# Block 2's MLP one pair later, and the y products of the last block behind its last h2

### What does this kernel compute?

```python
e = jnp.stack([tbl_f[ids[:, f]] for f in range(32)], axis=1)   # 512 x 32 x 256
iu, ju = jnp.triu_indices(32, k=1)
z = jnp.einsum('bnd,bmd->bnm', e, e)[:, iu, ju]                # 512 x 496
h = jnp.concatenate([z, dense_ctx], axis=1)                    # 512 x 512
h = jnp.maximum(h @ W_top1 + b_top1, 0.0)                      # 512 x 512
h = jnp.maximum(h @ W_top2 + b_top2, 0.0)                      # 512 x 256
y = h @ W_top3                                                 # 512 x 1
```

### What does the change do?

Block 2's h1 products go at pairs 49 to 52 rather than 48 to 51, its h2 at pair 54 rather than 53, and its y at pair 55 rather than 54. At the end TensorE takes the h2 of the third and fourth set right behind the last transpose, and the y products of all four sets behind them; before, the y products of sets 0 and 1 stood ahead of h2.

```diff
@@ mlp_stages
     for m in range(N1):
-        at.setdefault(FIRST_PAIR[3] + 4 + m, []).append(("h1", 2, m, 0, 1))
+        at.setdefault(FIRST_PAIR[3] + 5 + m, []).append(("h1", 2, m, 0, 1))
     for m in range(N2):
-        at.setdefault(FIRST_PAIR[3] + 9, []).append(("h2", 2, m))
-    at.setdefault(FIRST_PAIR[3] + 10, []).append(("y", 2))
+        at.setdefault(FIRST_PAIR[3] + 10, []).append(("h2", 2, m))
+    at.setdefault(FIRST_PAIR[3] + 11, []).append(("y", 2))
     return at
@@ the end of TensorE's program
             set_turn(SETS - 2)
             set_turn(SETS - 1)
-            set_y(0)
-            set_y(1)
             set_h2(SETS - 2)
             set_h2(SETS - 1)
-            set_y(SETS - 2)
-            set_y(SETS - 1)
+            for n in range(SETS):
+                set_y(n)
```

### What did one profiled run look like?

One profiled execution on the slowest core, in us unless ns is written; L12 is line 12 of the kernel. 1 busy time (PEld: TensorE's weight loads), 2 busy tenths in 40 slices (PEclk: granted clock), 3 DMA queues, 4 the chain that ended last, 5 costly groups with the idle time before them and its releaser, 6 DMA issues.

```text
span 164.8 us, 7924 instructions
## 1 busy us (share of the span) xinstructions
PE 141.4 (86%) x3214; PEld 119.9 (73%) x3214; DVE 91.4 (55%) x277; ACT 46.5 (28%) x143; POOL 112.5 (68%) x124
## 2 busy tenths in 40 slices
PE   6996996989799895699999694899894799999884
PEld 6995974778598684688988472589662788978673
DVE  3191335369738485186757742377776164746652
ACT  0003010414021540224625411056361220616240
POOL 4777777777777777777777777777777777774000
PEclk9999999999999999999999999599999579999999
DMA  1499579875846734457676544343334333333000
GB/s 43 149 328 326 175 218 334 272 254 178 289 116 177 220 106 124 121 170 219 192 237 192 163 128 114 106 115 116 104 109 135 107 105 113 109 99 99 4 4 4
DMA packets 11300, 25.44 MB, mean 154 GB/s; under 512 B 2958, under 2 KB 4574, under 8 KB 11264
## 3 DMA queue, kind: packets, MB, share of 16 engines
q0 software_dynamic: 5616, 15.34, 30.9%
q10 hardware_dynamic: 4860, 9.14, 17.4%
q1 hardware_dynamic: 788, 0.46, 1.0%
HBM read 24.71 MB, written 0.00 MB: 150 GB/s over the span
## 4 chain that ended last, share of the span: by engine, by line
PE 43%; DMA 26%; POOL 12%; DVE 8%; issue 6%; ACTq 3%; ACT 1%
DMA rows<-tables,idx 24%; POOL rows L402 12%; PE xt_ps L420 10%; PE hot_ps L471 8%; PE gram_ps L435 8%; PE act_ps L501 5%; PE dve_ps L501 3%; PE hot_ps L520 2%; DVE z L328 2%; ACTq L807 2%; DVE z L321 2%; DVE xt L337 2%; DMA z<-z 1%; PE act_ps L578 1%; PE gram_ps L520 1%
## 5 line engine op out<-in xcount | busy, mean ns | idle before, releaser
L402 POOL DMA_INDIRECT rows<-tables,idx x117 | 111.7, 955 | 37.0 <-issue 25.6
L420 PE MATMUL xt_ps<-ident,rows 128*128 128x128 f32 x232 | 41.4, 288 | 11.7 <-DMA rows<-tables,idx 11.5
L420 PEld LDWEIGHTS xt_ps<-ident,rows 128*128 128x128 f32 x232 | 27.3, 145 | 17.9 <-DMA rows<-tables,idx 16.0
L337 DVE COPY xt<-xt_ps 128x512 f32<-128x512 f32 (+1 forms) x32 | 21.8, 682 | 33.4 <-PE xt_ps L420 33.0
L471 PE MATMUL hot_ps<-mask,hot_sb 128*128 128x128 f32 x256 | 35.9, 286 | 3.4 <-ACT hot_xt L844 3.4
L471 PEld LDWEIGHTS hot_ps<-mask,hot_sb 128*128 128x128 f32 x256 | 30.7, 191 | 4.6 <-issue 3.5
L435 PEld LDWEIGHTS gram_ps<-xt 128*32 128x32 f32 x1920 | 21.4, 113 | 12.6 <-issue 9.6
L435 PE MATMUL gram_ps<-xt 128*32 128x32 f32 x1920 | 28.3, 200 | 1.7 <-DVE xt L337 1.5
L348 DVE COPY last_xt<-xt_ps 128x64 f32<-128x64 f32 x28 | 7.7, 274 | 24.2 <-PE xt_ps L420 23.8
L321 ACT COPY z<-gram_ps 32x128 f32<-32x128 f32 (+1 forms) x56 | 19.4, 346 | 5.0 <-PE gram_ps L435 4.2
L321 DVE COPY z<-gram_ps 32x128 f32<-32x128 f32 (+1 forms) x56 | 19.2, 342 | 0.9
(11 more groups left out here) (70 smaller groups left out, 81.2 us busy)
## 6 DMA issues: line engine op xcount, KB each, us to landing
single_rows<-tables SPq DMA_DIRECT2D x320, 1.0 KB
hot_sb<-hot_tables ACTq DMA_DIRECT2D x8, 512.0 KB, 5.0
w_sb<-w ACTq DMA_DIRECT2D x8, 256.0 KB
rows<-tables,idx POOLq DMA_INDIRECT x117
w_packed_sb<-w_packed ACTq DMA_DIRECT2D x5, 256.0 KB
single_rows<-tables ACTq DMA_DIRECT2D x64, 1.0 KB
hot_ids_sb<-hot_ids ACTq DMA_DIRECT2D x2, 256.0 KB, 4.3
w_sb<-w ACTq DMA_DIRECT2D x1, 512.0 KB
```

Source lines behind the costliest of these rows:

```text
L337: return copy(xt[:, bank, :, places].rearrange("p k l q f -> p k (l q f)"), xt_ps[:, bank, :, places].rearrange("p k l r -> p k (l r)"))
L402: pool.indirect_dma_start(rows[:, n % RING, :], None, tables, bass.IndirectOffsetOnAxis(idx[:, fetch:fetch + 1], 0)).then_inc(rows_landed[ ...
L420: last = nc.tensor.transpose(xt_ps[:, fetch // 2 % 2, k, fetch % 2, :], x[:, P * k:P * (k + 1)], ident[:])
```

### What were the times without the change?

| | before |
|---|---|
| time, median of 3 runs | 166.62 us (165.41 to 167.21) |
| the profiled execution's own time | 166.71 us |
| its span, first to last instruction | 164.8 us |
| TensorE matmul busy | 141.4 us (86%) |
| TensorE weight load busy | 119.9 us (73%) |
| GpSimd busy | 112.5 us (68%) |
| VectorE busy | 91.4 us (55%) |
| ScalarE busy | 46.5 us (28%) |
| mean granted TensorE clock | 0.969 |

### Did it help?

The edit saved 0.72% of the run time.

| | before | after |
|---|---|---|
| time, median | 166.63 us (20 runs, 165.41 to 168.91) | 165.48 us (20 runs, 164.53 to 166.40) |
| ratio | | 0.9928, 95% interval 0.9903 to 0.9953 |
| the profiled execution's own time | 166.71 us | 165.76 us |
| its span | 164.8 us | 163.9 us |
| mean granted TensorE clock | 0.969 | 0.948 |

The kernel became 1.15 us faster (0.7%). The page of the kernel after: span, busy times, and the granted clock in tenths over 40 slices of the span.

The account below looks back on a forecast made before the run. The prediction took TensorE's order to bind the kernel, the gathers close behind. From 166.6 us it subtracted 1.8 at the gathers and 0.2 at the end, giving 164.6 us, with a range of 163.8 to 166.1.

Parts of the forecast that it names:

- TensorE's order, with the gathers close behind: Where the change acts, TensorE's order was taken to bind the kernel, and the gathers to be the next limit.
- h1 near 129.0 us: Block 2's first h1 product was to start near 129.0 us, 0.2 later than before, after pair 49's rows landed.
- the wait broken into pieces under a microsecond: The 2.29 us wait for the moved dots was to become idle pieces under a microsecond, filled by transposes and gram.
- the clock up or soon back: With the wait before h1 broken up, the granted clock, 0.50 at 130 to 132 us, should stay up or recover sooner.
- a gather take 2.7 us from issue to use: Fetch 97, issued near 123.0 and used at 125.73 us, gave 2.7 us; by it fetch 99 was to land near 128.2.
- some 3 us ahead by 135 us: With the clock up or sooner back, TensorE was to be about 3 us ahead by 135 us, more than gathers allow.
- The 1.8 us that were forecast behind h1: At fetch 107, landing near 138.25 us with transposes at about 140.04 before, 1.8 us could be gained.
- Everything behind is TensorE's order: Behind fetch 107, TensorE's order and DVE copies hanging on it were to carry the 1.8 us to the end.
- two y products off the path: At the end, two y products leave the path between the last transpose and h2, for 0.18 us.
- a clock that stays low: Case of a clock that falls all the same and stays low to 134 us: only about 0.7 us remains, 165.9 us.

### Why was the prediction right in direction and range, and too large?

The forecast was 164.6 us, 2.0 less than before; the kernel took 165.48, 1.15 less. The main cause of the measured gain is that block 2's MLP (its layers h1, h2 and y) comes one pair later: alone this took 165.30 us (ratio 0.9892, interval 0.9824 to 0.9959), and the new order at the end alone 166.23 (0.9960, 0.9922 to 0.9997). In the profiled executions TensorE gained by it in two places, 1.11 us up to pair 58 if times are set against the gathers: 0.58 at the h1 products, and 0.53 in the order of h2 and y behind them. Of these only 0.34, in the second, repeats in every trace, and by the times neither h1 moved alone (0.9981, 0.9945 to 1.0017) nor h2 and y moved alone (0.9966, 0.9928 to 1.0005) is clear of no change. That the time lies in the range is in part luck: the clock stayed low, and a gain for which the forecast had no term made up some of that.

- **What bounds the kernel.** TensorE's order, with the gathers close behind: this held. From 134 to 150 us TensorE is busy without a break in both kernels. When idle transposes (products that nobody reads) kept the clock up in the changed kernel, it met the gathers at once, with waits of 0.40 and 0.48 us.
- **The step that failed: h1 near 129.0 us, the wait broken into pieces under a microsecond, and so the clock up or soon back.** The forecast let a gather take 2.7 us from issue to use, after a single one. The first gather of pair 49 (a pair is two gathers of 128 rows) took 3.75 us to land, and the chain of waits of the kernel before has gathers of 3.73 and 4.19 us as well. So a wait of 1.34 us was left, the transposes and the gram (the dots of the pair before) that were moved into the wait took 1.63 us at the low clock rather than 0.83 at the full one, and h1 started at 129.87. The clock went to its 1.2 GHz level at 127.3 us and came back at 134.2, as before (127.2 and 134.0). The Trainium skill, "TensorE: Matmul & The Clock Gate", section "Why this matters for your kernels", advises against long idle gaps between bursts of matmuls; here the clock fell behind a wait of 0.86 us and 0.4 us into the one of 1.34, so short waits with little work between them are to be avoided as well.
- **What work in the wait is worth at the low clock.** The forecast had the transposes and the gram in the wait, and a higher clock behind them, put TensorE some 3 us ahead by 135 us. In the trace TensorE resumed at 128.24 us rather than 128.84, but the clock returned no sooner. Work done 0.60 us earlier at half speed is worth 0.30, and TensorE had done the same work, up to the second h1 product and one more pair, at 135.14 us rather than 135.43. Set against gathers that ran 0.17 us later, that is 0.46, and 0.58 at pair 53. With h1 moved alone, the second gather of pair 49 was taken at 129.00 us and TensorE gained nothing (166.12 us, interval 0.9945 to 1.0017).
- **The clock, by itself.** The kernel before with nothing moved, and idle transposes in its waits, had a clock of 1.00 there in its trace and took 165.13 us (interval 0.9879 to 0.9953), 1.5 less. With them the changed kernel took 165.12 us, and pair 58 stood 0.8 us behind the last gather in both. The change and the clock are two ways to about the same time; they do not add up, since in the changed kernel the gathers come next. The 1.8 us that were forecast behind h1 thus hung on the clock, and they too counted on a gather of 2.7 us: with the clock up, the last gather that pair 53 needs was used 3.22 us after its issue (135.40 to 138.62), which leaves 1.28 of the 1.8.
- **"Everything behind is TensorE's order": true, but the order itself became shorter**, and the forecast has no term for that. With h2 behind the sums of the last block's first set (the first layer of 32 samples) and y right ahead of that set's h2, the same list of work takes 9.51 to 9.52 us in four traces, and 9.86 to 10.22 in four with the old places. h2 takes 1.88 rather than 1.98 us, and y with the set's h2 is shorter too. The second set's sums take 1.9 us rather than 2.1 to 2.3, but they took 1.9 with the old places as well when idle transposes kept the clock up. So 0.34 us belong to the order, and for the rest of the 0.53 the cause is open.
- **The end.** 0.18 us were forecast for two y products off the path. The stretch from the last transpose to the last y product went from 2.04 to 1.94 us: the bias products of h2, which partly ran beside the y products, now stand on the path by themselves (0.25 us rather than 0.14).

For a clock that stays low the prediction had 165.9 us, 0.7 less than before. With the 0.34 us of the order, which it missed, that makes 1.0, against 1.15 measured. That the sum comes near shows little, since the gain at h1 is there in one of three profiled executions at the low clock.

### What carries over to other kernels?

Work that was filled into a wait gained half its time here, since the clock fell all the same. Look at the granted clock over the microseconds behind a wait before pricing it, and try idle matmuls there first: here they were worth as much as the whole rearrangement. Price a gather by the spread of its times in the trace, and not by one of them. Where an engine is full, read also what the new neighbours of a moved product cost or save.

### What did the runs show of the hardware?

In the kernel before and the one after, the clock fell behind one idle piece of under a microsecond (0.87 and 0.86 us) and 0.6 and 0.4 us into the next. With h1 moved alone it fell at 127.1 us while TensorE ran transposes, behind a wait of 1.42 us. It came back at 134.0 us in the kernel before and at 134.2 in the one after, though TensorE resumed 0.6 us earlier in the second; in all six traces without the idle transposes it was low for 6.8 us. Idle transposes of 0.11 us each in the waits kept it at 1.00 there.

Gathers took from 2.7 to 4.9 us from issue to landing or use. From the chains of waits, first two of the kernel before, then one of the kernel after:

```profile
99.19 4.19 DMA rows<-tables,idx
...
112.96 3.73 DMA rows<-tables,idx
```

```profile
116.92 4.75 DMA rows<-tables,idx
```

The 3.75 us of pair 49's first gather fell into the time in which ScalarE moved the dots (123.4 to 126.9 us) and SyncE loaded single rows. The Trainium skill, "DMA: Bandwidth & Descriptors", section "Issuing engines are not separate DMA queues", says that DMAs issued from different engines share the same 16 DMA engines and interleave. The trace agrees in so far as all three kinds are under way there. But the gather of 4.75 us had landed, at 121.67, before the first of these moves was issued, and no run here took the moves away, so they are not shown to be the cause.

The last gather of one execution took 4.9 us, from 149.47 to 154.38, and TensorE waited 1.15 us for it. An earlier TensorE lays such late landings bare.
